# A four-layer graph network on 12,500 nodes and 400,000 edges: VectorE's waits for its own increments become drains, and GpSimd's gathers in EdgeConv wait for TensorE's work of three groups back

**Profiler page.** One profiled execution on the slowest core, in us unless ns is written; L12 is line 12 of the kernel. 1 busy time (PEld: TensorE's weight loads), 2 busy tenths in 40 slices (PEclk: granted clock), 3 DMA queues, 4 the chain that ended last, 5 costly groups with the idle time before them and its releaser, 6 DMA issues.

```text
span 17325.0 us, 127100 instructions
## 1 busy us (share of the span) xinstructions
PE 4857.8 (28%) x21002; PEld 3802.1 (22%) x21002; DVE 7639.6 (44%) x17556; ACT 1055.9 (6%) x4649; POOL 12818.8 (74%) x13050
## 2 busy tenths in 40 slices
PE   3222222221777777777710000000061000000002
PEld 2111111110666666666500000000040000000001
DVE  6554454543555555555521111111134555555555
ACT  0000000000000000000100000000031000000000
POOL 4777777777777777777667777777766777777775
PEclk8555555555555555555555555555585555555555
DMA  3322222221333333333212222222233333333332
GB/s 79 86 79 75 78 76 75 79 75 57 107 104 107 106 105 105 104 105 105 68 46 53 52 51 53 52 53 51 52 130 117 105 108 106 106 106 106 108 105 55
DMA packets 1464873, 1467.51 MB, mean 85 GB/s; under 512 B 727276, under 2 KB 1226435, under 8 KB 1464678
## 3 DMA queue, kind: packets, MB, share of 16 engines
q1 hardware_dynamic: 1029846, 830.49, 15.9%
q0 software_dynamic: 416960, 533.81, 13.1%
q10 hardware_dynamic: 18000, 102.41, 1.5%
HBM read 863.07 MB, written 602.69 MB: 85 GB/s over the span
## 4 chain that ended last, share of the span: by engine, by line
POOL 51%; issue 19%; PE 3%; DVE 1%; POOLq 1%; DMA 0%; ACT 0%; DVEq 0%; ACTq 0%; SPq 0%
POOL gat L613 50%; PE pair L1072 1%; POOL start_rows L592 1%; PE pair L1106 0%; PE bank L1022 0%; PE bank L1023 0%; PE pair L1017 0%; DVE yb L1684 0%; PE bank L1059 0%; POOLq L610 0%; PE bank L1064 0%; POOL r L630 0%; PE pair L862 0%; POOLq L611 0%; DVE sel L1681 0%
## 5 line engine op out<-in xcount | busy, mean ns | idle before, releaser
L580 POOL DMA_INDIRECT perm<-at,ag_idx x3125 | 3080.8, 986 | 1103.6 <-issue 952.4
L613 POOL DMA_INDIRECT gat<-tab_b,gi x3125 | 3182.1, 1018 | 952.4 <-issue 951.8
L613 POOL DMA_INDIRECT gat<-tab_x,gi x3125 | 2984.5, 955 | 1054.4 <-issue 1054.4
L613 POOL DMA_INDIRECT gat<-tab_t,gi x3125 | 3032.1, 970 | 952.3 <-issue 952.3
L1001 PE MATMUL pair<-ident,tails 128*64 128x128 f32 (+1 forms) x20 | 4.9, 421 | 7957.5 <-DVE tails L1433 4006.7
L1542 DVE TENSOR_TENSOR run_sb<-p,gat 128x320 f32<-128x320 f32 x625 | 318.7, 510 | 3277.0 <-DMA gat<-tab_x,gi 3277.0
L980 PE MATMUL pair<-blk,ohb 128*128 128x65 f32 x7500 | 1762.9, 422 | 0.0
L1001 PEld LDWEIGHTS pair<-ident,tails 128*64 128x64 f32 (+1 forms) x20 | 3.1, 169 | 7959.2 <-DVE tails L1433 4007.5
L980 PEld LDWEIGHTS pair<-blk,ohb 128*128 128x128 f32 x7500 | 1645.1, 329 | 73.7 <-DVE ohb L1372 0.3
L1250 DVE TENSOR_TENSOR oh_s<-iota_bf,st_sh 128x490 bf16<-128x490 bf16 x625 | 418.2, 669 | 1709.8 <-DMA perm<-at,ag_idx 1707.5
L1642 DVE TENSOR_TENSOR pr<-gat,cur 128x320 f32<-128x320 f32 x625 | 307.1, 491 | 1526.2 <-DMA gat<-tab_t,gi 1526.2
(11 more groups left out here) (285 smaller groups left out, 10813.5 us busy)
## 6 DMA issues: line engine op xcount, KB each, us to landing
edge<-start_rows SPq DMA_DIRECT2D x250, 800.0 KB, 5.1
run<-run_sb SPq DMA_DIRECT2D x250, 800.0 KB, 4.1
blk<-perm SPq DMA_DIRECT2D x750, 165.0 KB, 2.3
run<-run_sb SPq DMA_DIRECT2D x125, 900.0 KB, 4.8
at<-in_edge_attr SPq DMA_DIRECT2D x625, 160.0 KB, 4.8
start_rows<-zeros ACTq DMA_DIRECT2D x125, 800.0 KB
tab_t<-trow SPq DMA_DIRECT2D x98, 512.0 KB, 2.6
perm<-at,ag_idx POOLq DMA_INDIRECT x3125
```

The costliest lines, as they stand in the source:

```text
L580: pool.indirect_dma_start(perm_d, rows(perm_d, ag_idx[tp][:, k, s:s + 1]), at[tp][:, s, k, :], None).then_inc(a_sc[tp], 16)
L613: pool.indirect_dma_start(gat[:, k, s, 0:width], None, table, rows(table, gi[tp][:, s, k:k + 1])).then_inc(g_in[k], 16)
```

**Timings so far.**

| | before |
|---|---|
| median of 3 runs | 17328.55 us (17328.39 to 17333.17) |
| profiled execution, its own time | 17326.78 us |
| span of the profile | 17325.0 us |
| POOL busy | 12818.8 us (74%), 13050 instructions |
| DVE busy | 7639.6 us (44%) |
| PE busy, PE weight loads | 4857.8 us (28%), 3802.1 us (22%) |
| ACT busy | 1055.9 us (6%) |
| granted TensorE clock, mean | 0.52 |
| chain that ended last | POOL 51%, issue 19%, PE 3%, DVE 1%, POOLq 1% |

**Task.**

```python
# 0 EdgeConv
h = relu(concat([x[dst], x[src] - x[dst]]) @ W1 + b1)
out = segment_max(h @ W2 + b2, dst)
# 1 mean of edge_attr over src, then a two-layer MLP of [x, mean, u]
v_e = segment_sum(edge_attr, src) / maximum(count, 1)
# 2 mean of x[src] over dst, gate, linear
h = segment_sum(x[src], dst) / maximum(deg, 1)
# 3 typed attention: per edge k[src], q[dst], v[src] with weights by edge type
ex = exp(a - segment_max(a, dst)[dst])
h = segment_sum(m * ex / segment_sum(ex, dst)[dst], dst)
x = layernorm(x + layer(x))          # after each of the four
```

**Modification.** VectorE, in passes b, c and d: operations whose result only VectorE itself needs no longer increment a semaphore, the waits for VectorE's own semaphores are gone, and `v.drain()` stands before operations that depend on an earlier one; a `nop` follows the waits at the start of each tile. GpSimd, in pass b: from the second tile on, `tensor_steps` stands before each group and waits for `b_msg` (the messages of four groups back, which TensorE makes after the transposes of three groups back) and for `p_mm` (the bucket sums of three groups back). The diff is whole.

```diff
--- before.py
+++ after.py
@@ -601,11 +601,19 @@
             for i in range(2):
                 pool.wait_ge(l_out[i], 16 + 8 * NBAT)
 
+            def tensor_steps(t, k):
+
+                opened = [i for step in SPREAD[:(k + 2) % KS + 1] for i in step]
+                pool.wait_ge(b_msg, t * KS + (k - 3))
+                pool.wait_ge(p_mm, t * PER + len(opened) - (PER if k < 3 else 0))
+
             def gathers(c, table, width, staged, per, used):
                 def body(t, tp, first):
                     pool.wait_ge(staged, (t + 1) * per)
                     pool.nop(nofuse=True)
                     for k in range(KS):
+                        if c == "b" and not first:
+                            tensor_steps(t, k)
                         if not first:
                             pool.wait_ge(used, t * KS + (k - KS + 1))
                             pool.nop(nofuse=True)
@@ -1347,14 +1355,13 @@
                 return zst[:, :, 0:width] if first else run_view(1 - tp, width)[:, :, KS - 1, :]
 
             def open_max(t, tp, k, first):
-                TT(p1[:], previous(tp, k, F, first), spread(pn[tp][:, :, k], F), ALU.add).then_inc(b_p1, 1)
+                TT(p1[:], previous(tp, k, F, first), spread(pn[tp][:, :, k], F), ALU.add)
 
             def run_max(t, tp, k):
                 n = t * KS + k
                 if k == 0:
                     v.wait_ge(r_out[tp], sides(0, t, tp))
                 v.wait_ge(b_msg, n + 1)
-                v.wait_ge(b_p1, n + 1)
                 TT(run_view(tp, F)[:, :, k, :], p1[:],
                    bank[2 + (tp + k) % 2][:, 0:SUB * F].rearrange("p (s f) -> p s f", s=SUB), ALU.max
                    ).then_inc(b_s, 1)
@@ -1384,25 +1391,21 @@
             def phase_b(t, tp, first):
                 v.wait_ge(b_st, t * 3 + 3)
                 v.wait_ge(e_in[tp], sides(0, t, tp))
+                v.nop(nofuse=True)
                 for k in range(KS):
                     n = t * KS + k
                     back = (t, tp, k - 2) if k >= 2 else None if first else (t - 1, 1 - tp, k + KS - 2)
                     was_first = first and k == 2
-                    if not (first and k == 0):
-                        v.wait_ge(b_a, n)
-                    TT(t1[:], cur[:], spread(ct[tp][:, :, k], F), ALU.mult).then_inc(b_t1, 1)
+                    v.drain()
+                    TT(t1[:], cur[:], spread(ct[tp][:, :, k], F), ALU.mult)
                     if back:
-                        if not was_first:
-                            v.wait_ge(b_s, n - 2)
                         open_max(*back, was_first)
-                    v.wait_ge(b_t1, n + 1)
-                    if not (first and k == 0):
-                        v.wait_ge(b_u, n)
+                    v.drain()
                     TT(cur[:], t1[:], edge0[tp][:, :, k, :], ALU.add).then_inc(b_a, 1)
                     if back:
                         run_max(*back)
+                    v.drain()
                     gathered(v, 0, t, k)
-                    v.wait_ge(b_a, n + 1)
                     if not (first and k < 2):
                         v.wait_ge(b_tr, n - 1)
                     TT(ub[(tp + k) % 2][:], cur[:], gat[:, k, :, 0:F], ALU.add).then_inc(b_u, 1)
@@ -1416,8 +1419,9 @@
             add_bucket(T * PER - 1, PER - 1, False)
             v.wait_ge(p_ac, T * PER)
             for k in (KS - 2, KS - 1):
-                v.wait_ge(b_s, (T - 1) * KS + k)
+                v.drain()
                 open_max(T - 1, 0, k, False)
+                v.drain()
                 run_max(T - 1, 0, k)
 
             klink = Link(v, ch_k, 0)
@@ -1532,12 +1536,12 @@
             def phase_c(t, tp, first):
                 v.wait_ge(c_st, t * 2 + 2)
                 v.wait_ge(r_out[tp], sides(1, t, tp))
+                v.nop(nofuse=True)
                 for k in range(KS):
                     n = t * KS + k
-                    if not (first and k == 0):
-                        v.wait_ge(c_s, n)
-                    TT(p1[:], previous(tp, k, F, first), spread(ct[tp][:, :, k], F), ALU.mult).then_inc(c_t1, 1)
-                    v.wait_ge(c_t1, n + 1)
+                    v.drain()
+                    TT(p1[:], previous(tp, k, F, first), spread(ct[tp][:, :, k], F), ALU.mult)
+                    v.drain()
                     gathered(v, 1, t, k)
                     TT(run_view(tp, F)[:, :, k, :], p1[:], gat[:, k, :, 0:F], ALU.add).then_inc(c_s, 1)
             each_iteration(v, phase_c)
@@ -1608,59 +1612,49 @@
 
             def decay(t, tp, k, first):
                 n, q = t * KS + k, (tp + k) % 2
-                if not (first and k == 0):
-                    v.wait_ge(d_acc, n)
-                TT(ta[:], before3(tp, k, first)[:, :, :, 0:HR], spread(al[q][:], HR), ALU.mult).then_inc(d_ta, 1)
+                TT(ta[:], before3(tp, k, first)[:, :, :, 0:HR], spread(al[q][:], HR), ALU.mult)
 
             def accumulate(t, tp, k):
                 n, q = t * KS + k, (tp + k) % 2
-                v.wait_ge(d_ta, n + 1)
-                v.wait_ge(d_wm, n + 1)
                 TT(rows3(tp)[:, :, k, :, 0:HR], ta[:], wm[q][:], ALU.add).then_inc(d_acc, 1)
 
             def phase_d(t, tp, first):
                 v.wait_ge(d_st, t * 3 + 3)
                 v.wait_ge(e_in[tp], sides(1, t, tp))
                 v.wait_ge(r_out[tp], sides(2, t, tp))
+                v.nop(nofuse=True)
                 for k in range(KS):
                     n, q = t * KS + k, (tp + k) % 2
                     back = (t, tp, k - 1) if k else None if first else (t - 1, 1 - tp, KS - 1)
-                    if not (first and k == 0):
-                        v.wait_ge(d_q, n)
-                    TT(t1[:], cur[:], spread(ct[tp][:, :, k], F), ALU.mult).then_inc(d_t1, 1)
+                    v.drain()
+                    TT(t1[:], cur[:], spread(ct[tp][:, :, k], F), ALU.mult)
                     if back:
                         weigh(*back)
-                    v.wait_ge(d_t1, n + 1)
-                    if not (first and k == 0):
-                        v.wait_ge(d_pr, n)
-                        v.wait_ge(d_ar, n)
+                    v.drain()
                     TT(cur[:], t1[:], edge0[tp][:, :, k, :], ALU.add).then_inc(d_q, 1)
                     if back:
                         decay(*back, first and k == 1)
-                    v.wait_ge(d_q, n + 1)
+                    v.drain()
                     gathered(v, 2, t, k)
                     TT(pr[:], gat[:, k, :, 0:F], cur[:], ALU.mult).then_inc(d_pr, 1)
                     if back:
                         accumulate(*back)
-                    v.wait_ge(d_pr, n + 1)
-                    if not (first and k == 0):
-                        v.wait_ge(d_dm, n * 2)
-                    v.tensor_reduce(ar[:], pr[:].rearrange("p s (h d) -> p s h d", h=H), AX, ALU.add
-                                    ).then_inc(d_ar, 1)
-                    TT(mp[:], before3(tp, k, first)[:, :, :, HR], spread(pn[tp][:, :, k], H), ALU.add
-                       ).then_inc(d_mp, 1)
-                    v.wait_ge(d_ar, n + 1)
-                    v.wait_ge(d_mp, n + 1)
+                    v.drain()
+                    v.tensor_reduce(ar[:], pr[:].rearrange("p s (h d) -> p s h d", h=H), AX, ALU.add)
+                    TT(mp[:], before3(tp, k, first)[:, :, :, HR], spread(pn[tp][:, :, k], H), ALU.add)
+                    v.drain()
                     mx = rows3(tp)[:, :, k, :, HR]
-                    TT(mx, mp[:], ar[:], ALU.max).then_inc(d_m, 1)
-                    v.wait_ge(d_m, n + 1)
+                    TT(mx, mp[:], ar[:], ALU.max)
+                    v.drain()
                     if not (first and k < 2):
                         v.wait_ge(d_ex, n * 2 - 2)
                     TT(dm[q][:, 0], mp[:], mx, ALU.subtract).then_inc(d_dm, 1)
                     TT(dm[q][:, 1], ar[:], mx, ALU.subtract).then_inc(d_dm, 1)
             each_iteration(v, phase_d)
             weigh(T - 1, 0, KS - 1)
+            v.drain()
             decay(T - 1, 0, KS - 1, False)
+            v.drain()
             accumulate(T - 1, 0, KS - 1)
 
             def gather3(b):
```

**Effect.** New time over old: 1.0079, so slower.

The changed kernel takes 17465.5 us (median of 8 runs, 17457.8 to 17476.6), the kernel before 17328.6 us beside it: a ratio of 1.0079 (95% interval 1.0068 to 1.0090), slower by 137 us.

The account below looks back on a forecast made before the run. The prediction took GpSimd's gathers to bound the kernel, with removed VectorE waits and added GpSimd waits off the path or hidden. An indirect EdgeConv gain of 25 to 50 us, less drain lengthening, gave 17328.6 - 24, about 17305 us (17220 to 17360).

Parts of the forecast that it names:

- GpSimd as the bound of the passes: All three edge passes: GpSimd's 3125 gathers in each set the time, about 4134, 4039 and 3984 us.
- VectorE's own waits as moving nothing directly: VectorE waits for the gathers, not the reverse, so gains or losses on its own waits move nothing directly.
- GpSimd's added waits are hidden and met: EdgeConv: two waits per group hide in the 0.30 us gap before gathers; bucket sums end about 4 us early.
- The way to slower that was named: GpSimd's added waits not hidden: 0.2 us in each of 620 groups, 124 us, giving 17450 us; slower by over 0.2%: 0.20.
- pauses by drains let GpSimd in sooner in EdgeConv (pass b): EdgeConv gathers: drain pauses may recover a tenth to a fifth of the 244 us lost over 0.94 us, 25 to 50 us.
- the last term of the sum: Deduction from EdgeConv's 25 to 50 us gain for what the drains lengthen; no size of its own given.
- a toll that falls with VectorE's pauses: Gathers take 0.94 us undisturbed, 1.26 us beside back-to-back VectorE operations; 385 us lost in three passes, partly recoverable through drain pauses.

**Why the prediction was wrong.**

The prediction said 17305 us (17220 to 17360); it was 17465.5 us, slower by 137 us.

The main cause: in passes c and d the change moved VectorE's operations against the starts of GpSimd's gathers, so that more gathers start while a VectorE operation with two SBUF inputs is in flight, and each of these takes longer by what that operation has left less some 0.13 us. The gathers of pass c took 2984.5 us before and 3043.6 us after, those of pass d 3032.1 and 3138.1 us. With c and d put back and pass b left changed the kernel took 17301.9 us (the kernel before: 17329.8 us beside it).

Two terms are used below. The excess of a pass is the busy time of its 3125 gathers less 0.945 us for each, the time of an undisturbed one. In pass d, pr is the first operation on a landed group, and t (`t1` in the code) and cur are the two that make the next group's destination row.

Point by point:

- The prediction took GpSimd as the bound of the passes, and VectorE's own waits as moving nothing directly. That was right. VectorE's busy time rose by 237 us and the span by 130 us, and a kernel with a reduction of 0.49 us more on VectorE in each group of pass d than the changed one took 17283.4 us, less than the 17303.2 us of the kernel before beside it.
- That GpSimd's added waits are hidden and met was right: idle time before the gathers of pass b was 952.3 us after and 952.4 us before, and with these waits alone the kernel took 17319.6 us beside 17317.8 us. The way to slower that was named, 0.2 us for each group and 17450 us, gave nearly the measured time by a mechanism that didn't act; that is chance.
- That pauses by drains let GpSimd in sooner in EdgeConv (pass b), by 25 to 50 us, came out in size: 38.5 us less gather time, and 28 us less in a kernel changed there alone. The reason was loose; fewer gathers start with cur or p in flight (99 us of excess before, 19 us after), and those with the one-hot ohb in flight cost more (80 and 124 us).
- The step that failed is the last term of the sum. That sum was 25 to 50 us gained in EdgeConv, "less what the drains lengthen", 24 us in all. The term had no number of its own (from the middle of 25 to 50 us the 24 us leave it 14 us), and it was asked of pass b alone: c and d stood at nothing, without a reason. Measured, the gathers of c and d took 59.1 and 106.0 us more. The excess of a gather was treated as a toll that falls with VectorE's pauses, when the trace of the kernel before already held a case of what governs it: a gather of 1.26 us that started 0.03 us after a VectorE operation did.
- In pass c it wasn't the drain that cost. Before, the operation behind the landing of a group had to meet two waits, the landing and VectorE's own increment; after, one. It starts 0.05 to 0.06 us sooner, just ahead of a gather's start and not just behind. In the kernel before, with its own wait met on a nop first and no drain anywhere, c's gathers took 3053.7 us (2984.5 before); with drains and both waits 2984.0 us.
- In pass d the drains put t 2.41 us after pr and not 2.04, 0.05 us ahead of a gather's start in the timeline shown, and the following operations into the next one. pr itself also starts sooner: 1.66 us after its group's last gather has ended, in the median, and not 2.01 us (1.88 and 1.78 us in two other kernels with pass d as before). A reduction that moved t to 2.61 us put cur at 3.59 us, into flight for the next gather, and the excess of d was 158 us; a longer one that moved t to 2.81 us and cur to 3.79 us brought it to 53 us, on the same chip. In the changed kernel it was 185 us, in another session.

What stays open: why a two-input operation in flight prolongs a gather, which no run shows; in d the share of each operation was read from the trace, and not each was moved by itself; why an operation with one wait starts some 0.05 us sooner than one with two is told by the starts alone; and how large the loss is on another chip. Six empty nops ahead of t moved nothing, so that kernel stands for the changed one on a second chip, and it lost 55 us there.

**What to carry to other kernels.**

Where GpSimd's DMA issues set the pace, look at what VectorE has in flight at the moment each of them starts, not at VectorE's busy share: here a two-input operation of 0.49 us that started 0.1 us ahead cost 0.25 us, and the same one 0.05 us behind cost nothing. A change that takes waits off the other engine then needs a sum over these moments for every pass that it touches, also for those where the engine is mostly idle; and an operation can be moved on purpose, even later, to the far side of a start. Such gains hang on hundredths of a microsecond: the starts differed by about 0.02 us between the chips here, and the excess of one pass with the same code by up to 60 us.

**What the runs showed of the hardware.**

- A gather of 0.94 us that starts with a two-input VectorE operation in flight takes 0.94 us plus what is left of it less 0.13 to 0.15 us, when the operation started 0.05 us or more before and has over 0.17 us left: of 1769 such gathers after the change 1763 were prolonged, of 14,771 in all ten traces 14,729. With an operation in flight that reads at most one tile in SBUF (run_sb from p and bank, the reductions, the memset) none of 4276 was, among them 136 with 0.43 us left, in the mean, of a reduction added for the purpose (mean excess 0.00 us).
- What starts behind the gather's start cost nothing: in pass c of the kernel before, the 147 run_sb that started 0.05 to 0.30 us behind took their own 0.49 us, and the gathers 0.94 to 0.96 us. The 230 between 0.03 us ahead of the start and 0.02 us behind took 0.50 to 0.55 us, and the gathers 0.94 to 0.95 us.
- Four drains between pr and t put t 2.41 us after pr, in place of 2.04 us with waits alone, 0.09 us for each ((2.41 - 2.04) / 4); drains and waits together gave 2.60 us. In pass b cur starts 0.08 us before the end of p in the kernel before, and 0.08 us after it with the drain between them (medians).
- Six empty nops ahead of an operation that follows a drain did not move it: 2.41 us with and without them. One nop that carries the wait for a DMA moved the operation behind it by 0.06 to 0.07 us against the gathers' starts.
